# Loading the even partitions of the first generator chunk ahead of the up weights and x

### What is the reference?

```python
# layer 0, C = 64, D = 256, FF = 1024
scale = cond @ norm_w.T + 1.0
h = x * (scale[:, None, :] * rsqrt(mean(x * x) + 1e-6))
val, gate = split(h @ up_w.T)                 # up_w: 2048 x 256
h = val * gelu(gate)
hq = act_quant(h)                             # 8 bits for each token
y = hq @ weight_quant(down_w).T + x           # three levels, one scale
# layer 1, BN = 128
Wd_b = Wd + 0.1 * (cond @ Wdd.T + bdd)        # a matrix of its own for each sequence
Wu_b = Wu + 0.1 * (cond @ Wdu.T + bdu)        # Wdd, Wdu: 32768 x 64 each
down = relu(y @ Wd_b.T + bd)
out = y + down @ Wu_b.T + bu
```

### What does the change do?

`load_chunk(0)` issued both halves of chunk 0 behind the last up_w piece. Now the half with the even partitions (512 KB) is issued right behind cond, ahead of up_w piece 0, x and the up bias. The odd half and all that follows stay where they were. The semaphore and its count are the same.

```diff
+            def load_part(c, part):
+                rows = slice(part, P, PARTS)
+                sp.dma_start(chunk[rows, c % SLOTS], gen_w[c][rows]).then_inc(chunk_here[c % SLOTS], 16)
+
             def load_chunk(c):
                 slot = c % SLOTS
                 if c >= SLOTS:
                     sp.wait_ge(portion_made, c - SLOTS + 1)
                 if c < CHUNKS - 1:
                     for part in range(PARTS):
-                        rows = slice(part, P, PARTS)
-                        sp.dma_start(chunk[rows, slot], gen_w[c][rows]).then_inc(chunk_here[slot], 16)
+                        load_part(c, part)
                     return
...
             sp.dma_start(cond_norm_sb[:], cond_norm).then_inc(cond_norm_in, 16)
+            load_part(0, 0)
             load_up(0)
             sp.dma_start(x_in[:], x_rows).then_inc(x_here, 16)
             sp.dma_start(up_bias_row[:], up_bias).then_inc(up_bias_in, 16)
             for n in range(1, PIECES):
                 load_up(n)
-            load_chunk(0)
+            load_part(0, 1)
             load_chunk(1)
```

### What does the profiler show before the change?

One profiled execution on the slowest core, in us unless ns is written; L12 is line 12 of the kernel. 1 busy time (PEld: TensorE's weight loads), 2 busy tenths in 40 slices (PEclk: granted clock), 3 DMA queues, 4 the chain that ended last, 5 costly groups with the idle time before them and its releaser, 6 DMA issues.

```text
span 73.3 us, 1380 instructions; the slowest of 8 cores (72.8 to 73.3 us)
## 1 busy us (share of the span) xinstructions
PE 65.0 (89%) x496; PEld 41.8 (57%) x497; DVE 44.9 (61%) x88; ACT 29.9 (41%) x52; POOL 22.4 (31%) x48
## 2 busy tenths in 40 slices
PE   2999999999999998999999998999999588938830
PEld 2899966683886581856748345755775047103520
DVE  2103089899965963659999686966461841366730
ACT  5206569990365289598833076703202000000000
POOL 5102583870006013040260400459930404000410
PEclk9999999999999999999999999999999999999999
DMA  0979999999899999999999999999999999998502
GB/s 7 314 157 300 304 309 284 340 322 320 269 347 367 326 362 340 371 322 331 304 335 326 326 385 358 322 340 335 335 349 313 349 349 326 311 202 330 195 7 69
DMA packets 4569, 21.73 MB, mean 296 GB/s; under 512 B 721, under 2 KB 1234, under 8 KB 2514
## 3 DMA queue, kind: packets, MB, share of 16 engines
q1 hardware_dynamic: 4562, 21.64, 91.5%
HBM read 21.11 MB, written 0.52 MB: 295 GB/s over the span
## 4 chain that ended last, share of the span: by engine, by line
PE 55%; DMA 23%; DVE 7%; ACT 6%; issue 3%; SPq 1%; DVEq 0%
DMA chunk<-in_gen_w 23%; PE bank L565 11%; PE bank L668 9%; PE bank L567 9%; PE bank L566 9%; PE bank_g L615 8%; ACT down_size L349 3%; PE bank L592 3%; PE bank_t L581 2%; ACT hid L319 2%; DVE peak L420 2%; SPq L211 1%; PE bank_y L675 1%; ACT gelu L299 1%; DVE quant L434 1%
## 5 line engine op out<-in xcount | busy, mean ns | idle before, releaser
L192 POOL TENSOR_TENSOR w<-columns,base 128x256 f32<-128x256 f32 (+2 forms) x13 | 11.1, 855 | 39.1 <-DVE columns L475 25.8
L615 PE MATMUL bank_g<-chunk,cond_blocks 128*32 128x512 f32 (+1 forms) x128 | 16.2, 584 | 2.4 <-DMA chunk<-in_gen_w 2.4
L475 DVE STREAM_TRANSPOSE columns<-bank_g 128x512 f32<-128x512 f32 x15 | 10.7, 712 | 9.0 <-PE bank_g L615 8.8
L565 PE MATMUL bank<-up_hi,h_lo 128*128 128x512 f32 x32 | 13.3, 415 | 0.2
L567 PE MATMUL bank<-up_hi,h_hi 128*128 128x512 f32 x32 | 12.6, 392 | 0.0
L566 PE MATMUL bank<-up_lo,h_hi 128*128 128x512 f32 x32 | 12.5, 390 | 0.0
L299 ACT ACTIVATE gelu<-bank,rms 128x512 f32<-128x512 f32 x8 | 5.5, 688 | 7.7 <-PE bank L567 7.6
L565 PEld LDWEIGHTS bank<-up_hi,h_lo 128*128 128x128 f32 x32 | 6.0, 188 | 4.0 <-issue 1.6
L668 PE MATMUL bank<-dense 128*128 128x128 bf16 x60 | 6.7, 312 | 1.5 <-DVE dense L486 1.5
L412 DVE TENSOR_TENSOR hid<-gelu,bank 128x512 f32<-128x512 f32 x8 | 5.5, 686 | 4.1 <-ACT gelu L299 2.7
L668 PEld LDWEIGHTS bank<-dense 128*128 128x128 bf16 x60 | 6.2, 149 | 1.5 <-DVE dense L486 1.5
(11 more groups left out here) (82 smaller groups left out, 74.8 us busy)
## 6 DMA issues: line engine op xcount, KB each, us to landing
chunk<-in_gen_w SPq DMA_DIRECT2D x31, 512.0 KB, 18.7
up_raw<-in_up_w SPq DMA_DIRECT2D x4, 512.0 KB, 8.3
down_raw<-in_down_w SPq DMA_DIRECT2D x1, 1024.0 KB, 17.2
shared_sb<-in_shared_rows SPq DMA_DIRECT2D x1, 512.5 KB, 14.7
x_in<-in_x_rows SPq DMA_DIRECT2D x1, 512.0 KB, 6.2
chunk<-in_gen_w SPq DMA_DIRECT2D x2, 256.0 KB, 16.9
out<-out_sb SPq DMA_DIRECT2D x1, 256.0 KB, 4.1
cond_norm_sb<-in_cond_norm SPq DMA_DIRECT2D x1, 132.0 KB, 2.2
```

The source lines that it names most:

```text
L192: engine.tensor_tensor(w1[:, matrix, :, :, cols], made.rearrange("p n (k b) -> p b k n", k=K), shared, ALU.add).then_inc(placed, 1)
L475: dve.transpose(columns[:, q % COPIES, cols], portion_ps[q][:, cols]).then_inc(portion_turned, 1)
L565: pe.matmul(bank[:], lo, up_hi[:, piece, k, :], start=(k == 0), stop=False)
L615: last = pe.matmul(portion_ps[q][own, 0:steps * TILE], cond_blocks[:], chunk[:, slot, first:first + steps, own], start=True, stop=True, ti ...
```

### What were the times without the change?

| | |
|---|---|
| time, median of 3 runs | 75.12 us (74.66 to 75.44) |
| profiled execution | 75.06 us; span 73.3 us on its slowest core, 72.8 to 73.3 on the eight |
| granted TensorE clock, mean of each core | 0.990 to 1.000 |
| TensorE busy | 65.0 us (89%) |
| VectorE, ScalarE, GpSimd busy | 44.9, 29.9, 22.4 us |
| DMA queue, share of 16 engines | 91.5%, 21.64 MB |
| first issue: cond, up_w piece 0, x, the first half chunk | 0.74, 1.18, 1.65, 4.15 us |
| last piece of the last chunk: issue to landing | 51.71 us, 16.88 us |
| last portion, then last output add | start 68.63 us, 70.37 us |

### What did the forecast say?

The prediction took the load transfers to set the end. A 0.9 us later start, less 0.86 and 1.28 us of TensorE waiting, left 0.0 us of change: 75.1 us, range 74.3 to 75.9.

### Faster or slower?

Change in run time: +3.4%.

The changed kernel took 77.75 us in the median of 7 executions, beside 75.35 us for the kernel before in the same comparison: a ratio of 1.034 (95% interval 1.029 to 1.038), slower. The profiled execution took 77.78 us, with a span of 76.0 us on the slowest core.

A forecast was written before the change was run, and what follows sets the result against it.

The forecast's parts named there:

- no byte is added and the last landing stays: Load stream: the change removes and adds no byte; seven 1 MB slots stay queued, so the last landing does not move.
- x lands 1.6 us later: Front of the kernel: 512 KB ahead at 0.32 MB per us puts x at 9.45 in place of 7.85 us.
- the sum: Whole kernel: 0.9 - 0.86 - 1.28 is below zero, so the change costs 0.0 us at the end.
- TensorE's products start 0.9 us later: First products: h_hi starts at about 10.65 in place of 9.78 us, so TensorE's products start some 0.9 us later, as a chain.
- two squares on ScalarE: Front, behind x: ScalarE squares two tiles (1.15 us), then starts h_hi; TensorE's products wait through the first split.
- the waits for chunks near the end absorb the shift: TensorE near the end: waits of 0.86 us ahead of 58.87 and 1.28 us ahead of 65.33 take up the 0.9 us.
- The way to slower that the prediction named: Products slip by over 3 us and run past the last chunks: about 76.3 us; slower by over 1% had chance 0.20.
- weak stretch: Load stream at 4 to 5 us: 143 GB/s, share 0.46; closing it could give back up to 0.5 us.
- The rivals: Other explanations, no chances given: late loads at any clock; early half chunk disturbing the stream anywhere; its form (64 partitions, 8 KB each).

### Why was the prediction wrong?

The prediction was 75.1 us, no change; the kernel took 77.75 us, a ratio of 1.034 (1.029 to 1.038). The main cause: with 512 KB ahead of it, x came after TensorE's 44 warm products (products on constants) had ended. TensorE sat idle, its clock fell to the 1.2 GHz level on five of eight cores, and the first up products ran at half speed. TensorE's chain of work then came to the first half of `adapter_down`, near 51 us before, 2.9 to 5.2 us late on these five. That was more than the waits for chunks near the end could absorb, and they ended 0.5 to 2.7 us later. With 20 more warm products, and x nearly as late (10.36 us in the mean beside 10.65), the slowdown fell from 3.4% to 0.8%. With the old loads and 20 fewer warm products, so that x was on time but the products ran at half speed on six cores, the kernel was 1.8% slower (1.4 to 2.3).

Point by point:

- That no byte is added and the last landing stays held, but for two cores. The DMA share from 50 to 60 us was 1.00 on core 2 (0.99 before). The last piece of the last chunk landed at 67.9 to 68.7 us on six cores (68.5 to 69.1 on all eight before) and at 69.9 and 70.0 us on cores 1 and 7. On core 1, the slowest, TensorE came to it only at 71.06 us. Two cores that kept their clock through the first products ended at 72.1 and 72.3 us, before the 73.1 and 72.9 of the same cores in the kernel before.
- That x lands 1.6 us later was too little. The mean over the cores was 2.07 us (8.58 to 10.65 us), the single cores 0.84 to 3.94 us, and core 2, from which the sum took its 7.85 us, 3.20. On that core the stream itself was slower at the start: 1.27 MB in the first 8 us in place of 1.63, which at the sum's 0.32 MB per us is another 1.1 us. On core 1, with 3.94 us, it was 1.32 in place of 1.37 MB, which does not account for it. And 7.85 us was the earliest of the eight cores; the kernel's time is that of the slowest.
- That TensorE's products start 0.9 us later, and then go on as before, is the step that failed. It counted the delay and left the clock at full, though the warm products ended at 9.05 us and the sum put x at 9.45 us, so that an idle stretch was already in it. Measured on core 2: the first product 2.48 us later (13.17 in place of 10.69 us), and from there to the first portion another 2.29 us, as the products took 0.43 us each in place of 0.23 (portion 0 at 21.63 in place of 16.86 us, 4.77 us late). All 4.77 us were still there at the first half of `adapter_down`. On core 1 x was 3.94 us later and portion 0 was 5.15 us late.
- The path to those products was misread as well, with little effect. The sum let them wait for two squares on ScalarE. But in the kernel before, ScalarE's split of h waited 0.81 us for VectorE, which needs x as TensorE has turned it, and TensorE turned x only behind its warm products, at 8.89 us. At full clock the first product follows the first transpose by 1.8 us (8.89 to 10.69 before; 9.98 to 11.81 on core 0 after). So the first 0.9 us of x's lateness was free on this core, and the rest came through whole; for the x of the sum this path gives 0.7 us in place of 0.9.
- That the waits for chunks near the end absorb the shift was right in kind and a little low in size. The sum had 0.86 + 1.28 = 2.1 us of waiting. With the old loads and 64 warm products, a chain 2.04 us late on one core cost nothing (ratio 0.999, 0.996 to 1.003). At 4.77 us late core 2 ended 1.6 us later (74.9 in place of 73.3), so 3.2 us were absorbed there; at 5.16 us late core 1 ended 2.7 us later, so 2.5.
- The way to slower that the prediction named, in which a longer weak stretch of the load stream or a late start that idles TensorE until its clock falls makes the products slip by over 3 us, is the one that came true; on core 2 both parts of it came about. It was priced at 76.3 us, 1.45 us too low, and given a chance of at most 0.20 instead of entering the sum.

The rivals fell, one of them not quite. The same half chunk put behind x, still ahead of the other three up_w pieces, gave 0.998 (0.994 to 1.003): neither the early chunk as such nor those late pieces cost anything. Eight steps of all 128 partitions in front, in place of the even partitions, gave 1.022 (1.009 to 1.035) with x at 10.38 us in the mean: the slowdown does not need the form of the half chunk, but the interval leaves room for a part of it. That run also had x as late as the one with 64 warm products (10.36 us, ratio 1.008), and differs from it only in the form of the half and in its 44 warm products.

The Trainium skill, in "TensorE: Matmul & The Clock Gate", section "HAM oscillation — how this bites in real kernels", describes this mechanism: a wait for a DMA leaves TensorE idle, it is throttled, and the next tile's products start at the low level. This trace agrees in kind, with a granted clock of 0.50 from 14 to 18 us behind an idle stretch of 2.09 us. The waits in the page's kernel are longer than the 1.64 to 2.16 us that came ahead of the low clock on four cores here.

The spread of x over the cores bears on a page too. In "DMA: Bandwidth & Descriptors", section "Queues, rings and completion order", the Trainium skill says that one copy is split over the rings of up to 16 DMA engines, and that completion isn't in order of issue. The kernel waits for the full count of x's load, so for its slowest share. The runs show only the spread, 0.84 to 3.94 us for the same 512 KB in front; that the slowest share makes it is not shown.

What stays open: the 0.8% (0.4 to 1.2) that remained in the changed kernel with 64 warm products. It is not the 20 more warm products, which cost nothing with the old loads (0.999). A chain late by more than the 2.5 to 3.2 us of slack, on a core whose x is very late, would give it; no run isolated that. In the run with the old loads and 24 warm products, the slowest core of the profiled execution still waited 0.99 us for chunk 14, so its 1.8% came in part through a late chunk, and how the two shares divide is not known. Its 24 warm products never reached full speed, so it shows what the low clock costs and not what made it low. That the idle stretch brought the clock down in the changed kernel rests on the order of events on its cores (on core 2 idle to 11.16 us, transposes at full clock, low from 12.16 us) and on the clock staying up on all eight with 64 warm products.

### What carries over to other kernels?

When products on constants run until a load lands, to bring TensorE's clock up and keep it there, their number is tuned to that load: whatever is put ahead of the load, or whatever makes it later, also needs more of them. See from their durations whether they reached full speed at all. Price a delay ahead of TensorE's first real work as the delay plus the stretch at half speed behind it, and take the landing from all cores, as the latest one sets the time. A start that is late at full clock may be free where the load stream sets the end (up to 2.04 us late on a core, ratio 0.999); one that is followed by half-speed products may not be.

### What did the runs show of the hardware?

- The clock came up late. With 64 products on constants that began at 4.2 to 4.9 us, the first at full speed came at 7.1 to 10.3 us over sixteen cores of two kernels. The last 24 of 64 took 1.50 us on one core; 24 in a kernel that had no more took 2.74 us.
- The length of the idle stretch alone didn't tell whether the clock fell. It stayed up through the first products on a core idle for 1.22 us in the kernel before, and on one idle for 1.59 us with 64 warm products. With the half chunk in front as eight steps of all partitions, two cores idle for 1.12 and 1.14 us ran their transposes at full clock and lost it by their first or second product.
- The fall can come after the work has begun again: behind 2.09 us of idling the transposes ran at full clock for 1 us, and what followed at half speed.
- The profile's granted clock can miss a low stretch: it showed 1.00 where products took 0.63 us and followed by 0.43 us, the same as under a granted clock of 0.50, and it shows 1.00 over the slow warm products. The Trainium skill, in "TensorE: Matmul & The Clock Gate", section "Seeing it yourself", warns that the clock events of a trace are unreliable; the run with 24 warm products agrees.
- Low-clock stretches were not the same on all cores of one execution: of eight cores with the same program, three of the changed kernel ran their first products at full clock, the three with the earliest x (9.79 to 10.06 us), and five did not (10.55 to 12.56 us). The landing alone does not decide: with the eight steps in front a core with x at 9.82 us lost its clock.
